# Copying a chunk's sums out of PSUM two tiles behind the chunk instead of one

## The chip, the cores and the metric

The kernel runs on one core of a Trainium2 chip. The metric is device time in microseconds (us) of one execution, as the median of several runs. Below, PE is the matrix engine, DVE the vector engine, ACT the scalar engine, POOL the engine that issues the gathers, and PSUM the banks in which PE accumulates.

## The reference, cut to what matters

A graph layer with 16 relations, and after it a feed-forward layer with experts. The part around the change is the graph layer:

```python
x = x + gnn(layernorm(x), weight, edge_weight1, src, dst, edge_type_16)
# in gnn:
transformed = jnp.einsum('ni,rio->rno', h, weight)     # 3125 nodes, 16 relations, 256 -> 256
msg = transformed[rel_type, src] * norm                # 53125 edges, sorted by dst
out = jax.ops.segment_sum(msg, dst, num_segments=h.shape[0])
```

After it every token is normalised again, routed to 2 of 8 experts, and normalised at the end. That feed-forward part comes after the change and is not touched by it.

## The kernel before, in words

The kernel swaps sum and product: it first sums the scaled source rows by destination node and relation, and then multiplies those sums by the 16 weight matrices. The 53125 edges, sorted by destination, are cut into 416 tiles of 128 edges; three tiles make a chunk (139 chunks), and eleven chunks, 33 tiles, make a stage (13 stages). `t` counts tiles through the kernel, `i` the tiles within a stage, `c` the chunks and `s` the stages.

What happens to a tile, engine by engine:

- POOL (line 463) gathers its 128 source rows into `gath`, which has 8 buffers (`GS`); gather `t` waits for the low part of tile `t - 8`.
- ACT (`high_part`, line 571) scales the rows and writes their high part into `ghi`, 4 buffers (`HS`); it waits for the gather, and until tile `t - 4` has been summed.
- DVE (`select`, lines 811 and 813) makes the 0/1 matrix that says which edge belongs to which node and relation; there is one buffer for each place in a chunk, so it waits until tile `t - 3` has been summed. Then `low_part` (line 802) writes the rest of the scaled rows into `glo` and releases PE for the tile.
- PE (`sum_tile`, lines 1153 to 1156) adds the tile's sums to the chunk's window in PSUM. There are two windows, used in turn by even and odd chunks.

When the three tiles of a chunk are summed, ACT copies the window into the stage's table of sums (`keep_chunk`, lines 586 and 588), and DVE adds the one node that the chunk shares with the chunk before it (`join_chunk`, line 831, which waits for ACT's copy). For each of the two, where in its program this stands is set by `EVAC_LAG`: in the loop over tiles, ACT does `high_part(t)` and then the copy of the chunk whose last tile is `t - EVAC_LAG`; DVE does `select(t)`, `low_part(t)` and then the addition. Each engine works its own program in order. The table's column of a chunk comes from a small register load (`load_offset`), one tile ahead of the copy and of the addition.

PE's order of work in stage `s` is: sum tile `i`; then, for `i` from 3 to 30, a share of the 64 products of stage `s - 1` with the weights (`transform`, line 1172); after tile 1 the transposes of the finished messages of stage `s - 2` (`messages_up`, line 1187); after tile 10 the transposes of normalised tokens (`tokens_down`, line 1198). So tiles 31, 32 and the next stage's 0, 1, 2 stand on PE without products between them. This stretch is called the stage boundary below; the chunk of tiles 30 to 32 ends in it.

The other work on ACT and DVE hangs on the same loop: at `i` = 0 the copy of the second half of the messages of stage `s - 2` (ACT, `keep_messages`, line 597) and the addition of its shared node (DVE, `join_messages`, line 839, behind a register load, `first_node`); at `i` = 2 DVE's `add_messages` (lines 848 to 857), which waits for `messages_up`; at 4 and 5 `reciprocal_root`, at 7 `normalise` (line 882); at 11 ACT's `transpose_back` (line 563); at 18 and 19 the first half of the messages of stage `s - 1` (lines 597, 839), with its `first_node` at 15. `messages_up` waits for both of `keep_messages` and `join_messages` of its stage.

Of the kernel before, what the change touches and what calls it, by code (L numbers as in the profile page):

```python
# [48 lines left out]

GS, HS = 8, 4  # L50
TSTART, TEND = 3, 31
EVAC_LAG = 1

TG = 2 * P
NG = -(-NT * P // TG)
# [13 lines left out]
def chunk_tiles(c):  # L69
    return min(CT, NTL - c * CT)  # L70
# [25 lines left out]
def gnn_ffn(nc, x_in, src_in, dst_in, rel_in, norm_in, w_in, wr_in, br_in, w1_in, b1_in, w2_in, b2_in,  # L96
# [5 lines left out]
    with ctx:  # L102
# [14 lines left out]
        def sem(name):  # L117
            return ctx.enter_context(nc.semaphore(name))
# [123 lines left out]
        agg_copied, agg_joined, y_ready, acc_copied, acc_joined = (  # L242
            sem("agg_copied"), sem("agg_joined"), sem("y_ready"), sem("acc_copied"), sem("acc_joined"))
# [37 lines left out]
        def chunk_window(b, first, last):  # L281
            return psum[b][:, :, 0:N_RELS * CW].rearrange("p h (r n) -> p h r n", n=CW)[:, :, :, first:last]
# [246 lines left out]
        def _(act):  # L529
# [37 lines left out]
            def high_part(t):  # L567
                act.wait_ge(gathered[t % GS], 16 * (t // GS + 1))
                if t >= HS:
                    act.wait_ge(tile_summed, t - HS + 1)  # L570
                A.activation(ghi[:, t % HS, :], gath[:, t % GS, :], ACT.Copy, scale=norm_col[:, t:t + 1]  # L571
                             ).then_inc(ghi_ready, 1)
# [5 lines left out]
            def keep_chunk(c, off):  # L578
                s, i = divmod(c, SC)
                act.wait_ge(tile_summed, c * CT + chunk_tiles(c))  # L580
                if i == 0:
                    if s >= 2:
                        act.wait_ge(y_ready, KH * (s - 1))
                    else:
                        act.wait_ge(tails_zeroed, s + 1)
                    A.activation(agg[s % 2][:, :, :, 0:CW], chunk_window(c % 2, 0, CW), ACT.Copy).then_inc(agg_copied, 1)
                else:
                    A.activation(agg[s % 2][:, :, :, bass.ds(off + 1, CW - 1)], chunk_window(c % 2, 1, CW), ACT.Copy  # L588
                                 ).then_inc(agg_copied, 1)

# [31 lines left out]
            with act.Else():  # L622
                off = w0 = None
                for t in range(NTL):
                    s, i = divmod(t, SC * CT)
                    high_part(t)
                    c, j = divmod(t - EVAC_LAG, CT)
                    if c >= 0 and j == CT - 2:
                        off = load_offset(c)
                    if c >= 0 and j == CT - 1:  # L630
                        keep_chunk(c, off)
                    if s >= 1 and i == 15:
                        w0 = first_node(s - 1)
                    if s >= 1 and i == 18:
                        keep_messages(s - 1, 0, w0)
                    if s >= 2 and i == 0:
                        w0 = first_node(s - 2)
                        keep_messages(s - 2, 1, w0)
                    if s >= 2 and i == 11:
                        transpose_back(s - 2)  # L640
                off = load_offset(NC - 1)
                keep_chunk(NC - 1, off)
                w0 = first_node(NS - 2)
                keep_messages(NS - 2, 1, w0)
                transpose_back(NS - 2)
                w0 = first_node(NS - 1)
                for h in range(KH):
                    keep_messages(NS - 1, h, w0)
                transpose_back(NS - 1)
# [54 lines left out]
        def _(dve):  # L704
# [95 lines left out]
            def low_part(t):  # L800
                dve.wait_ge(ghi_ready, t + 1)
                V.scalar_tensor_tensor(out=glo[:, t % HS, :], in0=gath[:, t % GS, :], scalar=norm_col[:, t:t + 1],  # L802
                                       in1=ghi[:, t % HS, :].bitcast(F32), op0=ALU.mult, op1=ALU.subtract
                                       ).then_inc(glo_ready, 1)
# [127 lines left out]
            with dve.Else():  # L932
                off = w0 = None
                for t in range(NTL):
                    s, i = divmod(t, SC * CT)
                    select(t)
                    low_part(t)
                    c, j = divmod(t - EVAC_LAG, CT)
                    if c >= 0 and j == CT - 2:
# [391 lines left out]
```

## Time and profile before

| | us |
|---|---|
| median of 3 runs | 949.88 |
| lowest, highest | 947.31, 956.29 |
| the profiled execution, its own time | 944.0 |
| its span, first to last instruction | 942.2 |

The profile shows one execution. Times are counted from the start of its span. In a timeline row stand the start, the length, the engine, the line, the operation, the tiles written and read, and in brackets the idle time of the engine just before and what ended it. "issue" is time in which the engine waited for nothing that the profile shows. PE's matmuls are pipelined and their ends are modelled, so starts are safer to read than ends. PEclk is the clock granted to PE as a share of full speed; 0.50 is the lower of its two levels.

### The profile page before, as it was taken

The page shows a single profiled execution, that of the slowest core. Times are in us where ns is not written, and L with a number is a line of the kernel's source. Part 1 is how long each engine was busy: PE and PEld are TensorE (multiplying, and loading weights), DVE is VectorE, ACT ScalarE, POOL GpSimd, SP SyncE. Part 2 cuts the span into 40 slices and gives each one's busy share as a digit, 9 for nine tenths or more (in the row PEclk, how much of TensorE's full clock was granted, in tenths as well). Part 3 has the DMA queues.
Part 4 walks back from the last instruction along what each step waited for, and adds up shares of the span by engine and source line. Part 5 has one row for each costly group of instructions (what it writes and reads, how often), then busy time and mean ns, then how long its engine had stood idle before and what let it go on. Part 6 is the DMA issues. An engine that isn't in the chain of part 4 may idle for free.

```text
span 942.2 us, 15033 instructions
## 1 busy us (share of the span) xinstructions
PE 799.2 (85%) x4691; PEld 713.3 (76%) x4691; DVE 531.2 (56%) x1515; ACT 401.9 (43%) x873; POOL 546.1 (58%) x548
## 2 busy tenths in 40 slices
PE   1056998989899898989989898998989949999993
PEld 0045887878788787878878787877878949999993
DVE  6546446464554646555564645556553155788874
ACT  1245445445434444444544444443433037444440
POOL 8377766656666566566656656565660013666654
PEclk9999899989999999999999999999999969999997
DMA  6833323222222222222223222222220410000000
GB/s 206 274 117 100 102 86 89 83 74 81 83 74 85 79 84 79 79 80 77 86 74 88 79 77 82 79 85 73 85 77 19 180 49 8 24 22 22 22 22 25
DMA packets 38270, 75.61 MB, mean 80 GB/s; under 512 B 7771, under 2 KB 22560, under 8 KB 38196
## 3 DMA queue, kind: packets, MB, share of 16 engines
q0 software_dynamic: 19968, 54.55, 19.8%
q1 hardware_dynamic: 18228, 20.18, 6.7%
q8 instruction: 33, 0.54, 0.2%
q14 instruction: 41, 0.34, 0.1%
HBM read 68.30 MB, written 6.40 MB: 79 GB/s over the span
## 4 chain that ended last, share of the span: by engine, by line
PE 72%; DVE 13%; issue 7%; ACT 2%; DMA 2%; POOL 1%; DVEq 1%; SPq 1%; ACTq 0%; POOLq 0%
PE bank L1172 34%; PE agg_ps L1156 9%; PE agg_ps L1155 8%; PE agg_ps L1153 6%; DVE glo L802 4%; PE agg_ps L1111 3%; PE agg_ps L1113 2%; PE agg_ps L1112 2%; PE bank L1112 2%; PE bank L1111 2%; PE bank L1113 2%; DVE sel_next L813 1%; PE bank L1187 1%; DVE x L848 1%; ACT acc L563 1%
## 5 line engine op out<-in xcount | busy, mean ns | idle before, releaser
L463 POOL DMA_INDIRECT gath<-table,idx_col x416 | 425.3, 1022 | 242.3 <-DVE glo L802 186.7
L1172 PE MATMUL bank<-agg,w 128*128 128x264 f32 (+1 forms) x1664 | 416.8, 382 | 0.2 <-issue 0.2
L1172 PEld LDWEIGHTS bank<-agg,w 128*128 128x128 f32 x1664 | 289.7, 191 | 32.0 <-ACT agg L588 0.6
L588 ACT ACTIVATE agg<-agg_ps 128x864 f32 x126 | 114.9, 912 | 297.7 <-PE agg_ps L1156 297.7
L1155 PE MATMUL agg_ps<-sel_next,ghi 128*128 128x256 f32 x554 | 197.3, 376 | 38.2 <-DVE glo L802 38.2
L802 DVE SCALAR_TENSOR_TENSOR glo<-gath,norm_col,ghi 128x256 fp32r<-128x256 f32 x416 | 198.6, 477 | 45.7 <-ACT ghi L571 45.3
L571 ACT ACTIVATE ghi<-gath,norm_col 128x256 fp32r<-128x256 f32 x416 | 181.0, 501 | 18.2 <-DMA gath<-table,idx_col 18.2
L831 DVE TENSOR_TENSOR agg<-agg,agg_ps 128x32 f32 x126 | 26.6, 211 | 241.5 <-issue 200.9
L1153 PE MATMUL agg_ps<-sel_first,ghi 128*128 128x448 f32 x278 | 122.0, 461 | 44.4 <-DVE glo L802 44.0
L1155 PEld LDWEIGHTS agg_ps<-sel_next,ghi 128*128 128x128 f32 x554 | 112.0, 202 | 60.8 <-DVE glo L802 50.5
L1156 PE MATMUL agg_ps<-sel_next,glo 128*128 128x256 f32 x554 | 152.1, 295 | 0.0
L1156 PEld LDWEIGHTS agg_ps<-sel_next,glo 128*128 128x128 f32 x554 | 112.7, 204 | 5.6
L813 DVE TENSOR_SCALAR sel_next<-iota,key_col 128x256 fp32r<-128x256 f32 x277 | 99.0, 357 | 5.7 <-PE agg_ps L1156 4.6
L1153 PEld LDWEIGHTS agg_ps<-sel_first,ghi 128*128 128x128 f32 x278 | 54.1, 195 | 61.5 <-DVE glo L802 56.3
L1038 DVE TENSOR_TENSOR g_lo<-g,g_hi 128x512 fp32r<-128x512 f32 x52 | 68.5, 1349 | 31.6 <-ACT g_hi L694 31.5
L1156 PE MATMUL agg_ps<-sel_first,glo 128*128 128x256 f32 x278 | 79.9, 287 | 0.0
L688 ACT ACTIVATE g<-agg_ps,b1s 128x256 f32<-128x256 f32 x104 | 43.1, 465 | 64.2 <-PE agg_ps L1113 59.3
L811 DVE TENSOR_SCALAR sel_first<-iota,key_col 128x448 fp32r<-128x448 f32 x139 | 62.3, 448 | 10.3 <-issue 7.2
L1111 PE MATMUL agg_ps<-xs_hi,w_lo 128*128 128x256 f32 x208 | 61.9, 298 | 2.5 <-ACT g L688 1.2
L1113 PE MATMUL agg_ps<-xs_hi,w_hi 128*128 128x256 f32 x208 | 60.6, 291 | 0.0
L1112 PE MATMUL agg_ps<-xs_lo,w_hi 128*128 128x256 f32 x208 | 60.6, 291 | 0.0
L1156 PEld LDWEIGHTS agg_ps<-sel_first,glo 128*128 128x128 f32 x278 | 54.6, 197 | 3.0
(163 smaller groups left out, 829.3 us busy)
## 6 DMA issues: line engine op xcount, KB each, us to landing
gath<-table,idx_col POOLq DMA_INDIRECT x416, 2.8
w<-in_L_gnn_weight_dram SPq DMA_DIRECT2D x8, 512.0 KB, 8.0
w_all<-in_L_ffn_W_dram SPq DMA_DIRECT2D x8, 512.0 KB, 7.7
out_dram<-o SPq DMA_DIRECT2D x12, 256.0 KB, 2.1
x<-in_x_dram SPq DMA_DIRECT2D x3, 768.0 KB, 5.8
table<-xl SPq DMA_DIRECT2D x3, 768.0 KB
w_raw<-in_L_ffn_W_dram SPq DMA_DIRECT2D x2, 512.0 KB, 4.2
x<-in_x_dram SPq DMA_DIRECT2D x1, 512.0 KB, 3.8
```

Of the source, the lines that this page charges most:

```text
L463: V.indirect_dma_start(out=gath[:, t % GS, :], out_offset=None, in_=table, in_offset=bass.IndirectOffsetOnAxis(ap=idx_col[:, t:t + 1], axis=0)
L571: A.activation(ghi[:, t % HS, :], gath[:, t % GS, :], ACT.Copy, scale=norm_col[:, t:t + 1]).then_inc(ghi_ready, 1)
L588: A.activation(agg[s % 2][:, :, :, bass.ds(off + 1, CW - 1)], chunk_window(c % 2, 1, CW), ACT.Copy).then_inc(agg_copied, 1)
L802: V.scalar_tensor_tensor(out=glo[:, t % HS, :], in0=gath[:, t % GS, :], scalar=norm_col[:, t:t + 1], in1=ghi[:, t % HS, :].bitcast(F32), o ...
L813: V.tensor_scalar(sel_next[:, j - 1, :].rearrange("p (r n) -> p r n", n=WIN), iota[:].rearrange("p (r n) -> p r n", n=CW)[:, :, LO[j]:LO[j ...
L1111: mm(out_ap, a_lo, b_hi, start=first, stop=False)
L1112: mm(out_ap, a_hi, b_lo, start=False, stop=False)
L1113: return mm(out_ap, a_hi, b_hi, start=False, stop=last)
L1153: mm(chunk_window(b, 0, CW)[:, h], ghi[:, k, half], pick_all, start=True, stop=False)
L1155: mm(at_[:, h], ghi[:, k, half], pick, start=False, stop=False)
L1156: last = mm(at_[:, h], glo[:, k, half], pick, start=False, stop=end)
L1172: ins = mm(bank[4 + h][:, 0:n], w[:, r, kh, h * P:(h + 1) * P], agg[s % 2][:, kh, r, 0:n], start=rest == 0, stop=rest == KH * N_RELS - 1)
```

## The change

`EVAC_LAG` goes from 1 to 2, so in both programs the copy and the addition of chunk `c` (its last tile is `3c + 2`) stand behind the work for tile `3c + 4` instead of `3c + 3`. ACT's copy gets one more wait, for its own copy of the chunk before.

```diff
 TSTART, TEND = 3, 31
-EVAC_LAG = 1
+EVAC_LAG = 2
...
                 else:
+                    act.wait_ge(agg_copied, c)
                     A.activation(agg[s % 2][:, :, :, bass.ds(off + 1, CW - 1)], chunk_window(c % 2, 1, CW), ACT.Copy
                                  ).then_inc(agg_copied, 1)
```

The two loops that read the constant, before and after alike:

```python
c, j = divmod(t - EVAC_LAG, CT)
if c >= 0 and j == CT - 2:
    off = load_offset(c)
if c >= 0 and j == CT - 1:
    keep_chunk(c, off)        # on DVE: join_chunk(c, off)
```

## Rows read from the trace of the kernel before

**Rows 1.** The page: the chain of work that ended last, shares by engine.

```profile
PE 72%; DVE 13%; issue 7%; ACT 2%; DMA 2%; POOL 1%; DVEq 1%; SPq 1%; ACTq 0%; POOLq 0%
```

**Rows 2.** Waits of PE: line and releaser, us in all, times, longest.

```profile
PE agg_ps L1153 <- DVE glo L802: 44.0, 23, 19.0
PE agg_ps L1155 <- DVE glo L802: 38.2, 32, 2.4
```

**Rows 3.** Busy time of PE, PEld, DVE, ACT, POOL; then PEclk, DMA; three stretches.

```profile
198.44:254.03 55.59, 50.79 (x269) 44.26 (x269) 29.75 (x98) 24.65 (x54) 33.99 (x33) 0.94 0.27 79
...
308.53:363.00 54.47, 49.66 (x268) 43.44 (x268) 29.71 (x98) 24.60 (x54) 33.96 (x33) 0.97 0.27 80
...
309.00:310.00 1.00, 1.00 (x7) 1.00 (x7) 0.14 (x1) 0.00 (x0) 0.95 (x1) 0.50 0.17 66
```

**Rows 4.** Timeline of PE over one stage boundary.

```profile
303.31 1.05 PE L1172 MATMUL bank<-agg,w 128*128 128x264 f32 x4
...
305.46 0.47 PE L1153 MATMUL agg_ps<-sel_first,ghi 128*128 128x448 f32 x1
...
308.53 0.58 PE L1155 MATMUL agg_ps<-sel_next,ghi 128*128 128x256 f32 x1 [2.15 <-DVE glo L802]
...
309.55 1.05 PE L1187 MATMUL bank<-ident,acc 128*128 128x128 f32 x4
...
313.06 0.47 PE L1153 MATMUL agg_ps<-sel_first,ghi 128*128 128x448 f32 x1 [1.60 <-DVE glo L802]
```

**Rows 5.** Timeline of ACT over the same boundary.

```profile
305.57 0.93 ACT L588 ACTIVATE agg<-agg_ps 128x864 f32 x1 [1.44 <-PE agg_ps L1156]
306.39 0.38 ACT L597 ACTIVATE acc<-bank 128x263 f32 x1
```

**Rows 6.** Timeline of DVE over the same boundary.

```profile
304.93 0.48 DVE L802 SCALAR_TENSOR_TENSOR glo<-gath,norm_col,ghi 128x256 fp32r<-128x256 f32 x1
306.69 0.21 DVE L831 TENSOR_TENSOR agg<-agg,agg_ps 128x32 f32 x1 [1.28 <-PE agg_ps L1156]
307.56 0.15 DVE L839 TENSOR_TENSOR acc<-acc,bank 128x1 f32 x1 [0.67 <-issue]
...
308.01 0.47 DVE L802 SCALAR_TENSOR_TENSOR glo<-gath,norm_col,ghi 128x256 fp32r<-128x256 f32 x1
...
308.66 0.47 DVE L802 SCALAR_TENSOR_TENSOR glo<-gath,norm_col,ghi 128x256 fp32r<-128x256 f32 x1
310.64 0.75 DVE L848 TENSOR_TENSOR x<-x,bank 128x256 f32<-128x256 f32 x2 [1.51 <-PE bank L1187]
```

**Rows 7.** Timeline of PE: four transposes of messages after busy PE.

```profile
744.25 0.60 PE L1187 MATMUL bank<-ident,acc 128*128 128x128 f32 x4
```

**Rows 8.** Timeline of PE: the two later stalls of the same stage.

```profile
328.69 0.47 PE L1153 MATMUL agg_ps<-sel_first,ghi 128*128 128x448 f32 x1 [0.78 <-DVE glo L802]
...
335.46 0.39 PE L1155 MATMUL agg_ps<-sel_next,ghi 128*128 128x256 f32 x1 [0.25 <-DVE glo L802]
```

**Rows 9.** Timeline of PE: first stall of the boundary before stage 2.

```profile
146.31 0.38 PE L1155 MATMUL agg_ps<-sel_next,ghi 128*128 128x256 f32 x1 [1.35 <-DVE glo L802]
```

**Rows 10.** Timeline of PE: two chunks of stage 0, and tile 36.

```profile
70.23 0.39 PE L1155 MATMUL agg_ps<-sel_next,ghi 128*128 128x256 f32 x1 [1.23 <-DVE glo L802]
...
73.80 0.39 PE L1155 MATMUL agg_ps<-sel_next,ghi 128*128 128x256 f32 x1 [1.23 <-DVE glo L802]
...
97.66 0.58 PE L1153 MATMUL agg_ps<-sel_first,ghi 128*128 128x448 f32 x1
```

**Rows 11.** Timeline of POOL: gathers 1 and 40.

```profile
45.98 0.95 POOL L463 DMA_INDIRECT gath<-table,idx_col  x1 [0.30 <-issue]
...
97.18 1.05 POOL L463 DMA_INDIRECT gath<-table,idx_col  x1 [0.30 <-DVE glo L802]
```

**Rows 12.** The page, DMA issues: median us from issue to landing, last column.

```profile
gath<-table,idx_col POOLq DMA_INDIRECT x416, 2.8
```

**Rows 13.** Instructions of line 588: ns min/median/max, first and last start.

```profile
L588 ACTq FUSED_REGOPS  x126: 46/46/57, 60.9 to 732.7; - x126
```

## The prediction, made before the changed kernel was run

> **What bounds the kernel now.** I read the chain of work that ended last first: PE has 72% of it, DVE 13% [rows 1], so PE sets the time and DVE ends its waits. The next view, the waits of PE, says which: in the graph layer PE waits for practically one thing, the low part of a tile (line 802), 44.0 and 38.2 us in all [rows 2]. Of that 19.0 is the single wait for the first tile; some 63 us are left. The third view is where they lie. A stage lasts 54.47 us, with PE busy for 49.66 and, beside its own weight loads, no other engine over 34 [rows 3]. PE's timeline shows four stalls in it, the same in ten stages: 2.15 at tile 1, 1.60 at tile 3, 0.78 at tile 12, 0.25 at tile 16 [rows 4, 8]. Between them, where every tile has products beside it, PE does not wait. Stage 0 has no products at all, and there PE waits 1.23 in each chunk, one chunk every 3.57 us (70.23 to 73.80) [rows 10].
>
> So the question is what holds the low part back at those places. At the boundary it is the copy. The last tile of the chunk is summed at about 305.5; ACT copies at 305.57 and then does the messages' copy at 306.39 [rows 5]; DVE, standing in `join_chunk`, adds at 306.69, waits for the register of the next addition until 307.56, and only then makes matrix and low part of tile 1 (308.01) [rows 6]; PE has had one tile ready, tile 0 at 305.46, and starts tile 1 at 308.53 [rows 4]. During the wait the clock falls: between 309 and 310 PE is granted 0.50 [rows 3].
>
> **The change part by part.** Behind the copy stands one tile more that is already prepared. Nothing is removed, and no DMA or queue of SP is touched; 126 copies, 126 additions and their register loads move by one tile.
>
> *The boundary, ten times (stages 3 to 12).* With lag 2 the low part of tile 31 is ready before the copy of the chunk before, so tiles 32 and 0 each move up on DVE by one select-and-low pair, 0.65 (308.01 to 308.66) [rows 6]: tile 0's low part starts at 304.28 instead of 304.93. Behind it `keep_messages` and `join_messages` no longer stand behind the copy of 305.57. What releases them is the last product, in the group that starts at 303.31 and lasts 1.05 [rows 4], so ACT can copy from 304.4 on. DVE has two register loads in front of the addition now (`off` and `w0`); one cost 0.67 [rows 6], so I take 1.34, which puts line 839 at 305.65. From line 839's start to PE's start of tile 1 it took 0.97 (307.56 to 308.53), so PE can have tile 1 at about 306.6. PE itself comes free at 306.4. The stall of 2.15 shrinks to about 0.2. At the full clock the tile takes 0.65 (an estimate; it took 309.55 - 308.53 = 1.02 at 0.50) and the four transposes 0.60 [rows 7] instead of 1.05, so DVE's `add_messages` starts at 306.6 + 0.65 + 0.60 = 307.9 where it started at 310.64. DVE is free then: the join stays at 306.69, and tile 2's pair behind it ends about 0.87 later, at 307.56. From line 848 to tile 3 on PE nothing changes: 313.06 - 310.64 = 2.42. Tile 3 starts at 310.3 instead of 313.06. **Gain 2.75 each.** What is late next is the same chain of `add_messages`: PE will wait about 1.8 for tile 3, where it waited 1.60. Upper bound, if the loads hide: PE goes on at 306.4, 2.95. Lower bound, if tile 1 and the transposes stay at the half clock: 0.37 + 0.45 less, 1.9.
>
> *Tile 16, ten times, 0.25* [rows 8]. There the register load for the messages stands on DVE between the join and the select of tile 16. Now the join is a tile later and the load falls into time that DVE has to spare: gain 0.25, from 0 to 0.25. Tile 12's 0.78 stays: there ACT is in `transpose_back`, whose place against `high_part` does not move.
>
> *The boundary before stage 2* [rows 9]: the first stall, 1.35, goes, 1.3 taken; 0 if the second stall grows by it.
>
> *Stage 0.* The chain from the end of a chunk to the end of the next is now: copy and join 1.12 (305.57 to 306.69), select and low part 0.9, one tile 0.65, hand-overs 0.2, in all 2.9 instead of 3.57 [rows 5, 6, 10]. Eleven chunks would give 7.4. But POOL has 39 gathers from 45.98 to 97.18, 1.313 each, 3.94 a chunk, and never waits longer than its 0.30 [rows 11]; so far it lives on its lead of 8 buffers. Gather 36 starts at 45.98 + 35 x 1.313 = 91.9, lands 2.8 later [rows 12], and takes 0.5 on ACT, 0.5 on DVE and 0.1 to hand over: PE can have tile 36, the first with products, at 95.8; it had it at 97.66 [rows 10]. **Gain 1.9**, from 0 to 1.9 at this pace. At 1.25 a gather (0.95 and 0.30 [rows 11]) it would be 4.3. The Trainium skill, "SBUF — State Buffer", section "Who interferes with whom", says that some VectorE instructions lock GpSimd out of a port that they share for their whole length. That rule could set the slower gathers among POOL's rows, and if the new order of selects met them less often the sum would come to 914; no row shows which instruction met which gather, so the term stays at 1.9.
>
> *The added wait*, 126 times on ACT. No row has it; the nearest is the register operation ahead of the same copy, 46 ns [rows 13]. It waits for a copy that ended a chunk ago, and behind it stands the copy, which is itself waiting for PE (1.44 before the copy of rows 5). From 0 to 126 x 0.046 = 5.8 us on ACT, of which eleven, 0.5, lie on a boundary's chain; taken as 0, since the wait comes to its end under the longer one.
>
> *The other chunks*, some 115 with products beside them. After a chunk's end DVE has now the third tile, not the second, behind the join: it is ready 1.12 + 0.9 = 2.0 later. PE has two tiles and three groups of products before it, at least 2 x 0.65 + 3 x 0.7 = 3.4 (products by starts, 303.31 to tile 31 at about 304.0). So 1.4 of cover; gain 0 and loss 0. If the cover went, each 0.1 would cost 11 us.
>
> Sum: 10 x 2.75 + 10 x 0.25 + 1.3 + 1.9 = 33.2. The profiled execution took 944.0 (span 942.2 and 1.8 around it); 944.0 - 33.2 = 910.8. The median of the runs lies 5.9 above that execution; the same saving from 949.9 gives **916.7, say 917**. About 1% is what a measurement of this kernel can tell from no change.
>
> **The rivals.**
>
> *The clock eats part of it.* The wait for tile 3, 1.8, now stands directly before the products. In most of the ten stages the half clock was over by then, as at 313.06 (0.47 for the matmul that starts the tile) [rows 4]; in the stage that starts at 198.44 it was not, and that one lasted 55.59 against 54.47, at 0.94 against 0.97 [rows 3]: 1.1 more. If every boundary ran its transposes at half clock (0.45) and carried the half clock into the products (1.1), 2.75 would fall to 1.2: 12 + 2.5 + 1.3 + 1.9 = 17.7, 932. For it: the stall before tile 3 does not shrink. Against: the longer of the two stalls goes, and stalls of 0.78 left the clock alone. The Trainium skill, "TensorE: Matmul & The Clock Gate", section "A second HAM failure mode: psum-queue depth-cycling", says that short idle spells between groups of matmuls make the clock swing between its levels. By that rule 932 is the time; the trace agrees at 309 (0.50) only in part, since most stages keep 0.97.
>
> *The wait only moves.* If line 839 still comes late, because it waits for something other than its place in the program, `messages_up` starts where it did, and the boundary's gain goes from stall one into stall two. Left are 2.5 + 1.3 + 1.9 = 5.7: 944. For it: its 0.67 is down to "issue", not to the copy. Against: it starts 0.87 after the join before it, always behind it.
>
> *Slower: PSUM comes back late.* ACT's copy now stands behind `high_part` of one more tile, and so behind that tile's gather. PE needs the window back a chunk later, some 4.7 - 1.3 = 3.4 after the copy could start. From there every further delay is PE's: at 0.45 a chunk, 115 x 0.45 = 52 lost against 33 won, 969; it turns slower than before at 0.29. For it: POOL has no rest in stage 0. Against: in a stage POOL has 54.47 / 33 = 1.65 for a gather that needs 1.31, and 8 buffers.
>
> **How the numbers follow.** Forecast 0.70 (by itself 908 to 926); clock 0.14 (932); the wait only moves 0.10 (944); slower 0.06 (969). Faster by over 1% are the first two, 0.84; within 1% is the third, 0.10; slower 0.06. The range: all upper bounds together, 29.5 + 2.5 + 1.35 + 4.3 = 37.7, give 912, and the runs shown scatter by some 5 around that, so 907 below; above it takes in the clock's case with the same scatter, 936. That leaves out the last two, 0.16.
>
> **What would show it.** Right: stages of some 51.5 instead of 54.5; at tile 1 a stall under 0.5, at tile 3 one of about 1.8, at tile 12 still 0.78, at tile 16 none; line 597 ahead of line 588 at the boundary; line 848 about 1.2 behind the join of line 831 rather than 3.9; tile 36 near 95.8, with POOL as busy as before. Wrong: stages over 53 with a granted clock below 0.95 (the clock), line 839 still behind line 831 at the boundary (the wait moved), or new waits of PE for ACT's copy in the middle of a stage (PSUM).

## The result, and the profile after

| | before, us | after, us |
|---|---|---|
| median of 4 runs | 948.6 | 905.43 |
| lowest, highest | 945.01, 956.29 | 904.66, 906.36 |
| the profiled execution, its own time | 944.0 | 904.66 |
| its span | 942.2 | 902.8 |

The ratio is 0.9535, with a 95% interval of 0.9474 to 0.9596: faster by 4 to 5%. The prediction of 917 was right in direction and 1.3% too high, and 905.4 lies 1.6 below the low end of its range. In the new file all lines from 588 on stand one lower (802 is 803, 839 is 840, 1153 is 1154).

The chain of work that ended last, by engine, from the page of the kernel after:

```profile
PE 76%; DVE 10%; DMA 4%; ACT 3%; issue 3%; POOL 2%; SPq 1%; ACTq 0%; DVEq 0%; POOLq 0%
```

PE has 76% of it where it had 72, DVE 10 where it had 13 [rows 1]. The waits of PE after (line and releaser, us in all, times, longest):

```profile
PE agg_ps L1154 <- DVE glo L803: 26.5, 26, 1.9
PE agg_ps L1154 <- issue: 19.0, 1, 19.0
PE agg_ps L1156 <- DVE glo L803: 11.1, 29, 0.8
```

The wait for the first tile (19.0) is there as before; this time it has a row of its own. Without it PE waits 37.6 for the low part where it waited 63 [rows 2]. The waits that went are those of the later tiles of a chunk: 38.2, the longest 2.4, became 11.1, the longest 0.8.

PE's timeline over one stage boundary after, to hold against [rows 4]:

```profile
291.83 1.05 PE L1173 MATMUL bank<-agg,w 128*128 128x264 f32 x4
...
293.67 0.37 PE L1154 MATMUL agg_ps<-sel_first,ghi 128*128 128x448 f32 x1
...
294.64 0.39 PE L1156 MATMUL agg_ps<-sel_next,ghi 128*128 128x256 f32 x1 [0.15 <-DVE glo L803]
...
295.22 0.60 PE L1188 MATMUL bank<-ident,acc 128*128 128x128 f32 x4
296.01 0.39 PE L1156 MATMUL agg_ps<-sel_next,ghi 128*128 128x256 f32 x1 [0.19 <-DVE glo L803]
...
298.29 0.47 PE L1154 MATMUL agg_ps<-sel_first,ghi 128*128 128x448 f32 x1 [1.54 <-DVE glo L803]
```

The stall of 2.15 at tile 1 is 0.15 now, the transposes take 0.60 and not 1.05, and the stall at tile 3 stays, 1.54 for 1.60. From tile 0 to tile 3 it is 298.29 - 293.67 = 4.62, where it was 313.06 - 305.46 = 7.60. ACT and then DVE over the same boundary, to hold against [rows 5, 6]:

```profile
293.01 0.39 ACT L598 ACTIVATE acc<-bank 128x263 f32 x1 [0.75 <-PE bank L1173]
...
293.97 0.93 ACT L589 ACTIVATE agg<-agg_ps 128x864 f32 x1 [0.17 <-PE agg_ps L1157]
```

```profile
292.79 0.48 DVE L803 SCALAR_TENSOR_TENSOR glo<-gath,norm_col,ghi 128x256 fp32r<-128x256 f32 x1
293.78 0.15 DVE L840 TENSOR_TENSOR acc<-acc,bank 128x1 f32 x1 [0.50 <-ACT acc L598]
...
295.09 0.21 DVE L832 TENSOR_TENSOR agg<-agg,agg_ps 128x32 f32 x1 [0.50 <-issue]
...
295.87 0.74 DVE L849 TENSOR_TENSOR x<-x,bank 128x256 f32<-128x256 f32 x2
296.54 0.74 DVE L854 BATCH_NORM_STATS2 stat<-x 128x6 f32<-128x256 f32 x2
297.20 0.29 DVE L858 BATCH_NORM_AGGREGATE mv<-stat 128x2 f32<-128x6 f32 x2
```

The messages' copy (line 598) stands ahead of the chunk's copy (589), and their addition (840) 1.3 ahead of the chunk's (832); before, both stood behind. What PE waits for at tile 3 is DVE in `add_messages`, from 295.87 to 297.49, with matrix and low part of tile 3 behind it.

**Where the 39.4 went.** I measured every chunk from the start of its first matmul (line 1153 before, 1154 after) to that of the next chunk's, in both profiled executions, and took the difference:

| place | before - after, us | predicted |
|---|---|---|
| up to tile 36, stage 0 and the first tiles | 2.8 | 1.9 |
| rest of stage 1 | 1.8 | 0 |
| first chunk of stage 2 | 1.1 | 1.3 |
| first chunk of stages 3 to 12 | 28.9 | 27.5 |
| second chunk of stages 2 to 12 | -5.0 | 0 |
| chunk of tiles 15 to 17, stages 2 to 12 | 5.5 | 2.5 |
| chunk of tiles 30 to 32, stages 2 to 11 | 3.3 | in the 27.5 |
| behind the loop over tiles | 1.0 | 0 |
| sum | 39.4 | 33.2 |

The 27.5 was counted from the last products before the boundary to tile 3, so it stands against 28.9 and 3.3 together, 32.2. The 1.8 of stage 1 lies in the main in its second chunk, 5.65 before and 4.62 after, with the half clock on it before. Where the 1.0 behind the loop comes from stays open.

The loss in the second chunk is the clock. Windows of the kernel after (stretch, its length, busy time of PE, PEld, DVE, ACT, POOL, then PEclk, DMA share, GB/s): two whole stages, and two stretches at the start of the second of them:

```profile
298.29:348.97 50.68, 48.00 (x268) 42.28 (x269) 30.45 (x98) 25.10 (x55) 32.47 (x33) 1.00 0.29 86
348.97:401.63 52.66, 49.38 (x269) 43.53 (x269) 30.70 (x98) 25.15 (x55) 31.96 (x33) 0.97 0.29 85
349.00:351.00 2.00, 2.00 (x6) 1.81 (x7) 1.83 (x9) 0.62 (x2) 1.51 (x2) 0.53 0.18 57
351.00:353.00 2.00, 2.00 (x8) 1.56 (x7) 1.79 (x9) 0.03 (x1) 1.61 (x2) 0.62 0.43 133
```

A stage takes 50.7 (54.5 before [rows 3]), but 52.7 where the lower of the two clock levels falls on the products behind tile 3. The second chunk then lasts 6.2 to 6.3 instead of 4.62. That is so in stages 2, 3, 6 and 10 of the kernel after; in the profiled execution of before it was so in stages 1 and 3 alone.

### The profile page after: what moved, and what is told of

Its sections match the earlier page's. It is cut to its first block, busy times and chain, and to the rows that moved or that the text cites. A ratio compares the mean times of both kernels' runs of the same rounds, so it can differ in the third digit from the quotient of the medians.

```text
span 902.8 us, 15159 instructions
## 1 busy us (share of the span) xinstructions
PE 785.4 (87%) x4691; PEld 704.7 (78%) x4691; DVE 542.7 (60%) x1515; ACT 409.7 (45%) x873; POOL 529.5 (59%) x548
## 4 chain that ended last, share of the span: by engine, by line
PE 76%; DVE 10%; DMA 4%; ACT 3%; issue 3%; POOL 2%; SPq 1%; ACTq 0%; DVEq 0%; POOLq 0%
PE bank L1173 39%; PE agg_ps L1157 9%; PE agg_ps L1154 6%; PE agg_ps L1156 6%; PE agg_ps L1112 3%; PE agg_ps L1114 2%; PE agg_ps L1113 2%; DMA gath<-table,idx_col 2%; DVE glo L803 2%; PE bank L1114 2%; PE bank L1113 2%; PE bank L1112 2%; ACT ghi L571 1%; DVE xl L737 1%; DVE x L849 1%
## 5 line engine op out<-in xcount | busy, mean ns | idle before, releaser
L463 POOL DMA_INDIRECT gath<-table,idx_col x416 | 408.6, 982 | 219.0 <-DVE glo L803 141.1
L571 ACT ACTIVATE ghi<-gath,norm_col 128x256 fp32r<-128x256 f32 x416 | 189.4, 503 | 53.2 <-DMA gath<-table,idx_col 33.2
L1156 PE MATMUL agg_ps<-sel_next,ghi 128*128 128x256 f32 x554 | 192.1, 369 | 11.5 <-DVE glo L803 11.1
L1157 PE MATMUL agg_ps<-sel_next,glo 128*128 128x256 f32 x554 | 146.3, 286 | 0.0
L1156 PEld LDWEIGHTS agg_ps<-sel_next,ghi 128*128 128x128 f32 x554 | 107.6, 194 | 28.5 <-DVE glo L803 20.8
L814 DVE TENSOR_SCALAR sel_next<-iota,key_col 128x256 fp32r<-128x256 f32 x277 | 102.8, 371 | 26.9 <-PE agg_ps L1157 20.9
L1157 PEld LDWEIGHTS agg_ps<-sel_next,glo 128*128 128x128 f32 x554 | 107.9, 195 | 6.9
```

The source lines that it names most:

```text
L463: V.indirect_dma_start(out=gath[:, t % GS, :], out_offset=None, in_=table, in_offset=bass.IndirectOffsetOnAxis(ap=idx_col[:, t:t + 1], axis=0)
L814: V.tensor_scalar(sel_next[:, j - 1, :].rearrange("p (r n) -> p r n", n=WIN), iota[:].rearrange("p (r n) -> p r n", n=CW)[:, :, LO[j]:LO[j ...
L1156: mm(at_[:, h], ghi[:, k, half], pick, start=False, stop=False)
L1157: last = mm(at_[:, h], glo[:, k, half], pick, start=False, stop=end)
```

## The experiments

All ran beside the kernel before on the same chip; its median was 946 to 950 from one set of runs to the next, so the ratio is what compares. The table holds what I read from each trace by the starts of the chunks: the mean of a stage's first chunk (stages 3 to 12), of its second (stages 2 to 11), in how many of stages 1 to 11 the second takes over 5.5, the chunk of tiles 15 to 17, and the time from tile 0 to tile 36. These columns come from one profiled execution of each kernel, whose own time can lie some us from the median.

| kernel | median, us | ratio (95%) | 1st chunk | 2nd chunk | over 5.5 | tiles 15-17 | 0 to 36 |
|---|---|---|---|---|---|---|---|
| before | 946 to 950 | 1 | 7.59 | 4.77 | 2 | 5.27 | 44.0 |
| after | 905.43 | 0.954 (0.947, 0.960) | 4.70 | 5.27 | 4 | 4.71 | 41.1 |
| wait_only | 945.65 | 0.999 (0.996, 1.002) | 7.57 | 4.78 | 1 | 5.25 | 45.5 |
| act_only | 953.68 | 1.006 (1.002, 1.009) | 7.45 | 5.39 | 4 | 5.24 | 44.5 |
| dve_only | 933.27 | 0.985 (0.980, 0.990) | 6.08 | 5.90 | 7 | 4.71 | 44.1 |
| msgs_first | 937.76 | 0.990 (0.984, 0.995) | 5.86 | 5.74 | 8 | 5.24 | 43.4 |
| msgs_behind | 933.06 | 0.982 (0.975, 0.990) | 5.67 | 7.10 | 11 | 4.71 | 41.1 |
| load_early | 947.94 | 0.998 (0.994, 1.002) | 7.06 | 6.30 | 9 | 4.72 | 44.1 |
| add_at3 | 884.14 | 0.931 (0.924, 0.938) | 3.07 | 4.79 | 0 | 4.71 | 41.1 |
| add_at4 | 884.02 | 0.930 (0.922, 0.937) | 3.08 | 4.61 | 1 | 4.71 | 41.1 |
| add4_lag1 | 934.47 | 0.988 (0.985, 0.990) | 5.27 | 6.05 | 9 | 5.24 | 44.6 |
| add4_tb13 | 872.82 | 0.922 (0.919, 0.924) | 3.07 | 4.61 | 1 | 4.71 | 42.1 |

### The added wait alone

The kernel after with the old lag, so that only the wait is left of the change:

```diff
-EVAC_LAG = 2
+EVAC_LAG = 1
```

> The kernel before with ACT's added wait alone, one tile behind as before. By the prediction it costs nothing, ratio 0.995 to 1.005, since it ends under the wait for PE; if each of 126 waits took its 46 ns on the path that sets the end, 6 us more, 955.

The ratio is 0.9987, and the stalls of the boundary are 2.15 and 1.60 as before. The 126 added waits cost nothing that can be measured here; the 6 of the other case would have been a ratio of 1.006, outside the interval.

### One engine's lag at a time

In `act_only` DVE's loop goes back to the old lag, in `dve_only` ACT's:

```diff
-c, j = divmod(t - EVAC_LAG, CT)
+c, j = divmod(t - 1, CT)
```

> Only ACT's copy stands two tiles behind; DVE's addition stays one tile behind. Theory 1 (a second prepared tile is what PE lacked): no gain, ratio to the kernel before 0.99 to 1.00, because DVE still makes the matrix and the low part of the chunk's second follower behind the addition; stage 0 keeps 3.5 to 3.6 us a chunk, the first chunk of a stage keeps 7.4 to 7.6. Theory 2 (taking the messages' copy and addition out of the chain is what gave the boundary its gain): the messages' copy is ahead of the chunk's copy here, so 0.3 to 0.4 us in each of ten boundaries, 945 against 949. Theory 3 (ACT's order alone matters): most of the 43 us, about 910.

> Only DVE's addition stands two tiles behind; ACT's copy stays one tile behind. Theory 1 (a second prepared tile): part of the gain, since DVE's matrix is ready but the high part of that tile still stands behind ACT's copy: low part of tile 1 some 1.9 to 2.2 us after the chunk's end instead of 2.9, stage 0 at 3.3 to 3.5 us a chunk, first chunk of a stage 5.8 to 6.5; in all 15 to 25 us, 924 to 934. Theory 2 (messages out of the chain): the messages' copy on ACT is still behind the chunk's copy, so the addition waits for it; 5 to 10 us only. Theory 3 (ACT's order alone): nothing.

ACT alone brings nothing, and costs half a per cent (its second chunks are long in four stages and not two). ACT, DVE and PE of `act_only` over the boundary before stage 5:

```profile
306.44 0.39 ACT L598 ACTIVATE acc<-bank 128x263 f32 x1 [0.75 <-PE bank L1173]
...
307.54 0.93 ACT L589 ACTIVATE agg<-agg_ps 128x864 f32 x1 [0.30 <-PE agg_ps L1157]
```

```profile
308.65 0.21 DVE L832 TENSOR_TENSOR agg<-agg,agg_ps 128x32 f32 x1 [1.28 <-PE agg_ps L1157]
309.52 0.15 DVE L840 TENSOR_TENSOR acc<-acc,bank 128x1 f32 x1 [0.67 <-issue]
```

```profile
310.49 0.58 PE L1156 MATMUL agg_ps<-sel_next,ghi 128*128 128x256 f32 x1 [2.16 <-DVE glo L803]
```

The messages' copy is early, at 306.44, but DVE still stands in the join of the chunk and comes to the messages at 309.52: stall 2.16, as before.

DVE alone brings a part. ACT and DVE of `dve_only`, the same boundary:

```profile
303.31 0.93 ACT L589 ACTIVATE agg<-agg_ps 128x864 f32 x1 [1.42 <-PE agg_ps L1157]
304.13 0.38 ACT L598 ACTIVATE acc<-bank 128x263 f32 x1
```

```profile
304.72 0.15 DVE L840 TENSOR_TENSOR acc<-acc,bank 128x1 f32 x1 [1.57 <-ACT acc L598]
```

Now DVE is at the messages early and waits 1.57 for their copy, which ACT does behind the chunk's. So each engine holds the other: the messages pass the chunk only where both programs let them. That answers the rival "the wait only moves": it is right for ACT alone, right in part for DVE alone (1.5 less in the first chunk, 1.1 more in the second), and wrong for both. Stage 0 says the same: from tile 0 to tile 36 the seven kernels with a lag of 1 on either engine took 43.4 to 45.5, the five with a lag of 2 on both 41.1 to 42.1.

### The messages ahead of the chunk, without the lag, and the lag without the messages

`msgs_first` is the kernel before with the `i == 0` blocks of ACT and DVE ahead of the copy and the addition. `msgs_behind` is the kernel after with these blocks a tile later, behind them:

```diff
-if s >= 2 and i == 0:      # on DVE: s >= 3
+if s >= 2 and i == 1:
```

> The kernel before (one tile behind), with one thing moved: at the first tile of a stage ACT's copy and DVE's addition of the messages stand ahead of the chunk's copy and addition, as they come to stand by the change. Theory 1: the boundary's first stall shrinks by what stood between join and select, 0.87 us, from 2.15 to about 1.3, and the half clock may go with it; first chunk of a stage 6.0 to 6.7 instead of 7.6, 9 to 16 us in all, 933 to 940; stage 0 stays at 3.57 a chunk. Theory 2 (this is all of the boundary's gain): first chunk 4.6 as with the change, about 30 us, 919.

> The changed kernel, with ACT's copy and DVE's addition of the messages moved back behind the chunk's copy and addition (from tile 0 to tile 1 of a stage). Theory 1 (two parts: a tile more in hand, and messages out of the chain): the stall at tile 1 stays small, but the transposes wait for line 840, which comes 0.87 us behind the addition; first chunk 5.4 to 5.8 instead of 4.62, some 9 to 12 us of the gain are lost, 914 to 918, more where the half clock follows. Theory 2 (the tile in hand alone does it): 905 as with the change. Theory 3 (messages alone): first chunk near 7.5, 935.

The first chunk falls from 7.59 to 5.86 by the order of the messages alone and to 5.67 by the lag alone, 1.7 and 1.9; both together take 2.9 (to 4.70). But neither part alone keeps what it wins: the second chunk grows by 1.0 in the one and by 2.3 in the other. PE of `msgs_behind` before stage 5, and a window behind it:

```profile
303.23 0.63 PE L1188 MATMUL bank<-ident,acc 128*128 128x128 f32 x4 [1.19 <-issue]
...
306.31 0.74 PE L1154 MATMUL agg_ps<-sel_first,ghi 128*128 128x448 f32 x1 [1.70 <-DVE glo L803]
```

```profile
307.00:308.00 1.00, 1.00 (x5) 0.94 (x4) 0.83 (x5) 0.05 (x1) 0.74 (x1) 0.50 0.00 0
```

Two stalls, together shorter than before's (2.89 for 3.75), and the clock is at half after the second, on the products; this second chunk lasts 7.53. First and second chunk together are 12.77, more than the 12.36 of before. So the time is 933 and not the 914 to 918 that was expected, and the 17 that `msgs_behind` still wins by its ratio does not come from these two chunks. Between the profiled executions it is 7.8 by spans (942.2 to 934.4): tile 16 gives 5.6, the chunk of tiles 30 to 32 gives 3.3, tile 36 comes 2.8 earlier, and the first and second chunks take 4.1 back, 7.6 in all. The other 9 are the distance of the two profiled executions from their medians: 6 below for the kernel before, 3 above for this one.

### DVE's register load before tile 16

The kernel before with the load for the first half of the messages two tiles earlier:

```diff
-if s >= 2 and i == 15:
+if s >= 2 and i == 13:
     w0 = first_node(s - 1)
```

> The kernel before, with DVE's register load for the messages moved from tile 15 to tile 13 of a stage, away from the addition that precedes it. Theory (the stall at tile 16 is that load standing between the addition and the select): the chunk of tiles 15 to 17 falls from 5.23 to 4.71 us, as with the change, all else as before; 10 x 0.52 = 5 us, ratio 0.994. Rival (the stall comes from the addition itself, being one tile behind): 5.2 us stay.

The cause is confirmed: the chunk of tiles 15 to 17 falls from 5.27 to 4.72, the whole of what the change gains there. DVE at tile 16, before and in `load_early`:

```profile
333.98 0.21 DVE L831 TENSOR_TENSOR agg<-agg,agg_ps 128x32 f32 x1 [2.61 <-issue]
334.65 0.35 DVE L813 TENSOR_SCALAR sel_next<-iota,key_col 128x256 fp32r<-128x256 f32 x1 [0.47 <-PE agg_ps L1156]
```

```profile
340.64 0.21 DVE L831 TENSOR_TENSOR agg<-agg,agg_ps 128x32 f32 x1 [2.00 <-issue]
340.76 0.55 DVE L813 TENSOR_SCALAR sel_next<-iota,key_col 128x256 fp32r<-128x256 f32 x1
```

The select follows the join at once: it starts 0.12 behind the join's start, and before it was 0.67. Yet the time stays, 947.9. In the profiled execution, what was won at tile 16 (5.4) came back, and more, at the boundary, which this edit does not touch: the first chunks are 5.3 shorter in all and the second 15.2 longer. PE of `load_early` at tile 3:

```profile
312.52 0.74 PE L1153 MATMUL agg_ps<-sel_first,ghi 128*128 128x448 f32 x1 [1.60 <-DVE glo L802]
...
313.86 2.84 PE L1172 MATMUL bank<-agg,w 128*128 128x264 f32 x6
```

The stall is 1.60 as before, but the matmul behind it takes 0.74 where it took 0.47 [rows 4]: the half clock outlasts the stall and lies on the products, in 9 of 11 stages, and the second chunk grows by 1.5. One trace cannot tell whether the edit brought that or this execution happened to have it; over all ten runs of `load_early` the granted clock was 0.941 to 0.953, in the mean 0.946, and 0.951 for the kernel before beside it, which speaks for the edit. A first chunk of `load_early` in stage 6, with stalls of 2.15 and 1.98 but no half clock:

```profile
361.79:368.48 6.69, 2.56 (x16) 2.05 (x16) 4.22 (x15) 4.30 (x9) 4.04 (x5) 1.00 0.30 88
```

It takes 6.69, and before, where the clock falls in this chunk, 7.60: so the half clock made 0.9 of the old first chunk.

### Taking away the last stall of the boundary

In the kernel after, `add_messages` moves from tile 2 to tile 3 or 4, `reciprocal_root` to 5 and 6, `normalise` to 8:

```diff
-if s >= 2 and i == 2:
+if s >= 2 and i == 4:
     add_messages(s - 2)
```

> The changed kernel, with add_messages a tile later (behind tile 3 instead of tile 2), and reciprocal_root and normalise a tile later too. Theory (what is left at the boundary is the chain of add_messages, and the half clock comes of the 1.5 us that PE stands still in front of the products): the stall at tile 3 goes, one of about 0.5 comes at tile 4; first chunk 3.1 instead of 4.62, second 5.1 instead of 4.62, and no second chunk of 6.26 any more (four had one); 10 to 17 us less than the change, 889 to 895. Rival (the half clock depends on more than this stall): the second chunks of 6.2 stay in some stages.

> The changed kernel, with add_messages two tiles later (behind tile 4), reciprocal_root behind tiles 5 and 6, normalise behind tile 8. Theory: no stall at tile 3 and none over 0.2 at tiles 4 and 5, since PE has two tiles and two groups of products while DVE works; first chunk 3.1, second 4.7, no half clock; 15 to 24 us less than the change, 882 to 891. Rival (DVE, with the Newton steps crowded behind it, becomes late at tiles 6 to 9): the gain of the first chunk comes back as stalls in the second and third.

Both take 884, 21 less than the kernel after; for `add_at3` that is more than the expected 10 to 17, and its second chunks took 4.8 and not the 5.1 that a stall at tile 4 was to make. PE of `add_at4` before stage 5, and a window over the whole stage behind it:

```profile
289.00 0.39 PE L1156 MATMUL agg_ps<-sel_next,ghi 128*128 128x256 f32 x1 [0.15 <-DVE glo L803]
...
290.37 0.39 PE L1156 MATMUL agg_ps<-sel_next,ghi 128*128 128x256 f32 x1 [0.18 <-DVE glo L803]
```

```profile
291.13:340.29 49.16, 48.05 (x269) 42.37 (x269) 30.35 (x98) 24.97 (x55) 33.33 (x34) 1.00 0.31 89
```

Tile 3 (291.13) has no wait, the clock is 1.00 over the whole stage, and no stage from 2 on has a long second chunk. The stall of 1.54 was worth 1.6 in each first chunk (4.70 to 3.08) and, with the half clock that it sometimes brought, 0.7 in the mean second chunk.

> The kernel with add_messages at tile 4, but with the copies and additions one tile behind the chunk again, as before the change. Theory (the second tile of lag is needed for tiles 1 and 2, add_messages holds tile 3 alone; two places, each with its own price): the first chunk keeps its stall at tile 1 and the half clock behind it and loses only the wait at tile 3, from 7.59 to about 6.0, and time falls from 949 by 11 x 1.6 to about 932; with the stall left at tile 1 and the products coming sooner behind it, the half clock falls on the products in most stages (second chunk 6.25 in place of 4.62), which gives 10 to 15 of it back: 932 to 945. Rival (add_messages at tile 4 alone brings the gain and the lag is no longer needed): first chunk near 3.1, about 890.

The same on the old lag (`EVAC_LAG` back to 1) gives 934.5, a ratio of 0.988 where the lag alone gives 0.954 and both 0.930. PE of `add4_lag1` before stage 5:

```profile
304.27 0.50 PE L1156 MATMUL agg_ps<-sel_next,ghi 128*128 128x256 f32 x1 [2.15 <-DVE glo L803]
...
305.21 1.05 PE L1188 MATMUL bank<-ident,acc 128*128 128x128 f32 x4
```

The first stall is untouched, and the second chunks are over 5.5 in nine stages. Not all of that is the clock: in stage 4 it is 1.00 over the whole second chunk, which takes 6.08 even so, with a wait for DVE at tile 5. PE there, and a window over the chunk:

```profile
256.94 0.39 PE L1156 MATMUL agg_ps<-sel_next,ghi 128*128 128x256 f32 x1 [0.54 <-DVE glo L803]
```

```profile
252.68:258.76 6.08, 5.36 (x28) 3.91 (x26) 4.45 (x17) 3.05 (x6) 3.78 (x4) 1.00 0.31 86
```

So on the old lag `add_messages` at tile 4 makes DVE late for tile 5, which it does not on the new one. The two places have each its own cause, as expected. By ratios the two edits together bring 7.0% against 4.6 + 1.2, a difference hardly wider than the intervals.

### The stall at tile 12

In `add_at4`, ACT's `transpose_back` behind tile 13 instead of tile 11:

```diff
-if s >= 2 and i == 11:
+if s >= 2 and i == 13:
     transpose_back(s - 2)
```

> The kernel with add_messages at tile 4 and the second tile of lag, and ACT's transpose_back behind the high part of tile 13 instead of tile 11. Theory (the stall of 0.79 at tile 12, the same in the kernels before and after, comes from ACT standing in transpose_back until PE has transposed behind tile 10, with the high part of tile 12 behind it): the stall goes, the chunk of tiles 9 to 11 falls from 6.30 to about 5.3 to 5.5 by starts, and time falls by 11 x 0.8 to 1.0, to about 873 to 875. Rival (the wait moves to tile 14 or 15, or the half clock that the stalls brought falls elsewhere): the sum of the chunks from tile 9 to 17 stays, 884.

ACT of `add_at4` at that place, and PE:

```profile
304.65 0.28 ACT L563 ACTIVATE acc<-bank 128x128 f32<-128x128 f32 x1 [3.28 <-PE bank L1199]
...
305.66 0.92 ACT L571 ACTIVATE ghi<-gath,norm_col 128x256 fp32r<-128x256 f32 x2
```

```profile
306.76 0.47 PE L1154 MATMUL agg_ps<-sel_first,ghi 128*128 128x448 f32 x1 [0.78 <-DVE glo L803]
```

ACT stood 3.28 waiting for PE's transposes with the high part of tile 12 behind it. With the move the chunk of tiles 9 to 11 falls from 6.30 to 5.15 (stages 3 to 11) and the time to 872.8: the cause that the prediction named for the 0.78 holds, and this version is the fastest of the study.

## Why the prediction was right or wrong

**What bounds the kernel: right.** PE's waits for the low part at the boundary were the place: 32.2 of the 39.4 lie in the ten boundaries that it priced.

**The boundary: right in its mechanism, 15% short in its size.** The predicted 2.75 runs from the last group of products to tile 3, 313.06 - 303.31 = 9.75 before, so the chunk of tiles 30 to 32 is in it. After it is 298.29 - 291.83 = 6.46, which is 3.29 less; in the mean of the ten boundaries it is 3.2 (28.9 + 3.3 in all), and that is above the term's upper bound of 2.95 too. Two steps were too dear. The first is "DVE has two register loads in front of the addition now ... so I take 1.34". From the start of tile 0's low part to the start of line 840 the prediction had 1.37 (304.28 to 305.65; from the end of that low part its own 1.34 leads to 306.1). The trace has 0.99 (292.79 to 293.78), and DVE's idle time in it, both loads and the wait for ACT's copy together, is 0.50. The second is "PE itself comes free at 306.4". That left tile 0 at 305.46, though the prediction had just moved tile 0's low part up by 0.65. After, tile 0 starts 1.84 behind the start of the products, where it started 2.15 behind; tile 1 starts 2.81 behind and not 3.29. The part from line 849 to tile 3 was taken as unchanged at 2.42, and is: 298.29 - 295.87. The experiments add what the prediction did not say: the order of the messages and the tile in hand are two causes of similar size, and the lag has to stand on both engines.

**Tile 16: cause right, term too small by half.** The prediction read 0.25 from PE's idle figure [rows 8]. By the starts of the chunks it is 0.51 to 0.55 in nine stages and 0.78 in stage 6, 5.5 in all and not 2.5, and `load_early` gives the same from the cause alone. PE's ends are modelled, so a stall that is read as idle time between an end and a start can come out too short, as here; start to start was the safe measure.

**The chunk of tiles 30 to 32: seen, and left out of the price.** It shrank by 0.33 in ten stages, 3.3, and that is most of what the boundary's term lacks. "Tiles 32 and 0 each move up on DVE by one select-and-low pair" stood in the prediction, but only tile 1 was priced. Tile 0 started at 305.46 because its low part was late (304.93 + 0.48 [rows 4, 6]); that this was a wait did not show as one in PE's row.

**Stage 0: formula right, pace a little off.** The prediction had POOL as the limit, and it is. POOL's first and last gather over 39 steps, ACT's high part of tile 36, and PE's start of it, after:

```profile
46.06 0.95 POOL L463 DMA_INDIRECT gath<-table,idx_col  x1 [0.30 <-issue]
...
96.19 0.95 POOL L463 DMA_INDIRECT gath<-table,idx_col  x1 [0.30 <-DVE glo L803]
```

```profile
93.77 0.51 ACT L571 ACTIVATE ghi<-gath,norm_col 128x256 fp32r<-128x256 f32 x1 [0.68 <-DMA gath<-table,idx_col]
```

```profile
94.86 0.47 PE L1154 MATMUL agg_ps<-sel_first,ghi 128*128 128x448 f32 x1 [0.34 <-DVE glo L803]
```

POOL rests 0.30 between gathers, as before, and ACT waits for the gather. The pace is (96.19 - 46.06) / 39 = 1.285 and not 1.313, so tile 36 comes at 94.86 and not at 95.8. At the 1.25 that the prediction held as its other bound, tile 36 would have come 1.2 earlier still, a gain of 4.0 in all (its 4.3 is 0.3 too much). The pace of one trace is not the lag's alone: `add4_tb13`, whose stage 0 is the program of the kernel after, had 1.313 and came to tile 36 at 95.88. POOL of `add4_tb13`:

```profile
45.99 0.95 POOL L463 DMA_INDIRECT gath<-table,idx_col  x1 [0.30 <-issue]
...
97.21 0.95 POOL L463 DMA_INDIRECT gath<-table,idx_col  x1 [0.30 <-DVE glo L803]
```

The Trainium skill, "SBUF — State Buffer", section "Who interferes with whom", says that some VectorE instructions lock GpSimd out of a port that they share. Whether selects and gathers met less often on it in the kernel after, no run tells.

**The clock: the rival held in four stages, inside the forecast.** The half clock fell on the products in stages 2, 3, 6 and 10. Stage 3 had it before as well, so it took 5.0 of the gain in the other three; the rival had given it 10 x 1.55. "Against: the longer of the two stalls goes" was the weak step. The two boundaries shown above have nearly the same stalls, 0.15 and 1.54 in the one, 0.17 and 1.58 in the other; the first stage then runs at 1.00, the second at 0.53 for two microseconds. PE of the second:

```profile
345.33 0.39 PE L1156 MATMUL agg_ps<-sel_next,ghi 128*128 128x256 f32 x1 [0.17 <-DVE glo L803]
...
348.97 0.65 PE L1154 MATMUL agg_ps<-sel_first,ghi 128*128 128x448 f32 x1 [1.58 <-DVE glo L803]
```

Stage 7 has 0.54 and 1.95 and keeps its clock, stage 2 has 0.68 and 1.00 and loses it. So neither the longest stall nor their sum told which stage would lose. What the runs do show is where the clock costs: before, it falls in the first chunk, where PE waits for DVE much of the time, and costs 0.9 there; on the products it costs 1.6 and more. In `dve_only`, `msgs_first` and `msgs_behind`, which shorten the boundary's stalls by a part, it lies on the products in 7 to 11 of 11 stages. With the stall at tile 3 gone, it is gone as well (`add_at3`, `add_at4`). The Trainium skill, "TensorE: Matmul & The Clock Gate", section "A second HAM failure mode: psum-queue depth-cycling", which the prediction weighed, says that short idle spells between groups of matmuls swing the clock. These runs agree in that the clock fell behind such stalls, onto the products in 0 to 11 of 11 stages.

**PSUM coming back late, and the added wait: as predicted.** No new wait of PE for ACT's copy appears, and `wait_only` shows no cost.

**From the profiled execution to the median: the largest miss, and the step that failed together with the terms above.** "The median of the runs lies 5.9 above that execution; the same saving from 949.9 gives 916.7" carried these 5.9 over. The kernel after lies only 0.8 above its own profiled execution. In 18 runs of the kernel before the time goes with the granted clock, from 943.0 at 0.958 to 954.6 at 0.947 (correlation -0.78). The execution that was profiled had 0.957, above the mean of 0.951, and the four runs of after, at 0.968 to 0.972, are nearly equal. So the offset of before is half clock that its profiled execution did not have, as far as a correlation can say.

Of the 11.6 between 917 and 905.4, 5.1 are this offset and 6.2 the terms, the rest is rounding. The terms: 4.7 more at the boundary, 3.0 at tile 16, 1.8 in stage 1, 1.0 behind the loop and 0.9 in stage 0; 5.0 less by the clock and 0.2 less before stage 2. Either part alone would have stayed inside the range; it took both. That the forecast came as near as 1.3% is in part luck, since the clock's 5.0, which it had only as a rival, made up for as much of the others. The range's low end of 907 had the upper bounds of the terms in it, but the offset in full, the tile 16 term at its short value, and the boundary at 2.95 where the runs had 3.2.

Of the signs that it named: stages of 51.5 (50.7, or 52.7 with half clock), a stall under 0.5 at tile 1 (0.15), 1.8 at tile 3 (1.54), 0.78 at tile 12 (there in the nine stages 3 to 11), none at tile 16, the messages' copy ahead (293.01 against 293.97), `add_messages` 1.2 behind the join (0.78).

## What to carry to other kernels

When two engines work in program order and each waits for the other, moving a step in one of the two programs shows the wait in the other and brings nothing or a part (1.006 and 0.985 here, 0.954 together): follow the chain through both before moving either. Price a stall by the starts of the instructions around it, not by the idle figure, move every tile that a moved step releases, and look whether the profiled execution is a typical one of its kernel before carrying its distance to the median over. And a small stall directly before the busiest stretch can be worth more than its length, since the clock that it lets fall is paid there: the last stall of 1.54 was worth some 21 us in all once it was gone.

## What the runs showed of the hardware

- Nearly the same pair of stalls on PE (0.15 and 1.54, 0.17 and 1.58) can leave the granted clock at 1.00 or at 0.53 over the next two microseconds, in one execution of one program. On the products such a fall cost 1.6 in the kernel after (6.25 for 4.62) and 2.9 in `msgs_behind` (7.53); in the first chunk of before, where PE waits much of the time, 0.9 (7.60 for 6.69).
- The half clock can come to a place that an edit does not touch: `load_early` changed nothing in the boundary's program (stalls of 2.15 and in most stages 1.60, as before), yet its second chunks took 6.30 where before's took 4.77, in one profiled execution of each. Why is open.
- A register load in DVE's program put 0.55 between the join and the select at tile 16 (0.67 from start to start with it, 0.12 without) and left DVE idle for 0.67 before line 839. Two loads ahead of line 840 in the kernel after, and the wait for ACT's copy with them, left it idle for 0.50.
